# The last 128 adjacency rows are transposed on TensorE into units that stay on chip for both products

**Profiler page.** One profiled execution on the slowest core, in us unless ns is written; L12 is line 12 of the kernel. 1 busy time (PEld: TensorE's weight loads), 2 busy tenths in 40 slices (PEclk: granted clock), 3 DMA queues, 4 the chain that ended last, 5 costly groups with the idle time before them and its releaser, 6 DMA issues.

```text
span 1973.3 us, 25810 instructions
## 1 busy us (share of the span) xinstructions
PE 1916.1 (97%) x8976; PEld 873.4 (44%) x8976; DVE 1061.7 (54%) x2028; ACT 826.3 (42%) x1844; POOL 122.0 (6%) x201
## 2 busy tenths in 40 slices
PE   6999999999999999999999999999999889899997
PEld 3444444444444444444444444444444333344443
DVE  7766566666666666666666666666566310001223
ACT  1455454544555545455445454445454301001112
POOL 0000000000000000000000000000000000002333
PEclk8999999999999999999999999999999999999999
DMA  9456299999999999999999999999999999999995
GB/s 288 80 118 130 73 235 225 225 227 229 229 229 220 229 226 231 221 231 222 224 222 238 231 222 221 229 228 227 230 219 233 243 336 359 373 319 371 394 394 208
DMA packets 823859, 473.12 MB, mean 240 GB/s; under 512 B 667952, under 2 KB 675632, under 8 KB 823472
## 3 DMA queue, kind: packets, MB, share of 16 engines
q1 hardware_dynamic: 814512, 454.69, 93.3%
q10 hardware_dynamic: 9216, 16.78, 2.3%
HBM read 223.09 MB, written 94.11 MB: 161 GB/s over the span
## 4 chain that ended last, share of the span: by engine, by line
PE 88%; DMA 5%; SPq 3%; DVE 3%; ACT 1%; issue 0%; POOL 0%; ACTq 0%; POOLq 0%; DVEq 0%
PE bank L477 14%; PE bank L475 14%; PE bank L476 14%; PE bank L555 11%; PE bank L556 11%; PE bank L557 11%; PE bank L627 4%; PE bank L629 4%; PE bank L628 4%; DMA xT<-at_dram 2%; SPq L458 1%; PE bank L593 1%; DVE x_max L859 1%; DMA xv<-at_dram 1%; DMA tsp<-tsp 1%; DMA xv<-in_x 0%
## 5 line engine op out<-in xcount | busy, mean ns | idle before, releaser
L714 ACT ACTIVATE tsp<-ring 128x512 f16<-128x512 f32 x252 | 159.0, 631 | 648.4 <-DMA tsp<-tsp 648.1
L978 DVE SCALAR_TENSOR_TENSOR ring<-bank,sc,adj_in 128x512 f32<-128x512 f32 x256 | 192.3, 751 | 403.0 <-PE bank L477 397.8
L555 PE MATMUL bank<-xv,tsp 128*128 128x512 f16 x1024 | 388.9, 380 | 10.8 <-DMA tsp<-tsp 6.6
L556 PE MATMUL bank<-xv,tsp 128*128 128x512 f16 x1024 | 388.8, 380 | 0.0
L557 PE MATMUL bank<-xv,tsp 128*128 128x512 f16 x1024 | 388.7, 380 | 0.0
L475 PE MATMUL bank<-xT,gT 128*128 128x512 f16 x1024 | 388.1, 379 | 0.0
L476 PE MATMUL bank<-xT,gT 128*128 128x512 f16 x1024 | 388.1, 379 | 0.0
L477 PE MATMUL bank<-xT,gT 128*128 128x512 f16 x1024 | 388.1, 379 | 0.0
L870 DVE SCALAR_TENSOR_TENSOR tsp<-adj_in,s_a,tsp 128x512 f16<-128x512 f32 x256 | 190.8, 745 | 77.3 <-ACT tsp L722 77.1
L722 ACT ACTIVATE tsp<-adj_in,s_a 128x512 f16<-128x512 f32 x256 | 181.3, 708 | 19.2 <-DMA xT<-tsp 18.8
L706 ACT ACTIVATE ring<-ring,bias 128x512 f32<-128x512 f32 x256 | 181.6, 709 | 7.4 <-DVE bias L995 7.4
(11 more groups left out here) (165 smaller groups left out, 2072.6 us busy)
## 6 DMA issues: line engine op xcount, KB each, us to landing
adj_in<-in_adj SPq DMA_DIRECT2D x256, 256.0 KB, 3.3
at_dram<-tsp SPq DMA_DIRECT2D x248, 256.0 KB, 3.2
xv<-at_dram SPq DMA_DIRECT2D x45, 1024.0 KB, 14.6
xT<-at_dram SPq DMA_DIRECT2D x41, 1024.0 KB, 15.2
adj_in<-at_dram SPq DMA_DIRECT2D x19, 1024.0 KB, 15.4
xv<-in_x SPq DMA_DIRECT2D x8, 1024.0 KB, 13.3
g_dram<-tsp SPq DMA_DIRECT2D x32, 256.0 KB, 3.9
gT<-g_dram SPq DMA_DIRECT2D x32, 256.0 KB, 3.6
```

Source lines behind the costliest of these rows:

```text
L555: pe.matmul(dst, ah, vh, start=(kb == 0 and j == 0), stop=False)
L556: pe.matmul(dst, ah, vl, start=False, stop=False)
L714: act.activation(p_split(e)[:, 0:BANK], p, ACT.Copy, scale=P_UP).then_inc(a_p, 1)
L978: dve.scalar_tensor_tensor(t, s_bank[s % S_BANKS][:, :], col["k_l"], adj_in[:, s % AR, :], ALU.mult, ALU.add).then_inc(v_add, 1)
```

**Old kernel.**

- median of 3 runs: 1974.14 us (1973.15 to 1974.77)
- the profiled execution: 1975.07 us
- its span in the trace: 1973.3 us
- TensorE matmul busy (PE): 1916.1 us (97%)
- VectorE busy (DVE): 1061.7 us (54%)
- ScalarE busy (ACT): 826.3 us (42%)
- GpSimd busy (POOL): 122.0 us (6%)
- HBM read, written: 223.09 MB, 94.11 MB

**Task.**

```python
def _L0_gnn_ref(x, spatial_encoding, edge_encoding, Wq, bq, Wk, bk, Wv, bv):
    q = x @ Wq.T + bq
    k = x @ Wk.T + bk
    v = x @ Wv.T + bv
    scale = 1.0 / jnp.sqrt(jnp.asarray(q.shape[-1], q.dtype))
    a = q @ k.T * scale + spatial_encoding + edge_encoding
    attn = jax.nn.softmax(a, axis=-1)
    return attn @ v

def _L1_gnn_ref(x, adj, W1, b1, W2, b2):
    h = jax.nn.relu(adj @ (x @ W1) + b1)
    out = adj @ (h @ W2) + b2
    return out

x = _layernorm(x + _L0_gnn_ref(x, adj, adj, ...), axis=-1)
x = _layernorm(x + _L1_gnn_ref(x, adj, ...), axis=-1)
```

**Modification.** The pieces of adj of the last 128 rows are no longer split in fp32 row order and transposed by DMA. TensorE transposes each in four 128 x 128 blocks, as fp32 with an identity matrix, into a PSUM bank; ScalarE and VectorE scale and split from there straight into the unit's slot. These rows are not stored any more. The eight units of the last chunk are held through both products, so that seven slots rotate in the first product, and the second product begins with the last chunk as well. y is loaded in seven pieces, each ahead of the unit that has use for it. The first two full unit loads (slots 8 and 9) are issued ahead of the last x1 store and transpose.

```diff
@@ -53,18 +53,19 @@
 Z_RING = 2
 O_RING = 4
 LAST = NC - 1
-ORDER = [[LAST] + list(range(LAST)), list(range(LAST))[::-1] + [LAST]]
+ORDER = [[LAST] + list(range(LAST)), [LAST] + list(range(LAST))[::-1]]
 KEYS = [list(range(KB)), ORDER[0]]
 TAIL = NS - KB
 OUT_AT = 1
 O_AT = (4, 7, 10, 13)
 STATS_DELAY, NORM_DELAY, STORE_DELAY = 1, 5, 6
 Y_LAST = (11, 14)
+ADJ_AT = (1, 2, 4, 5, 7, 8, 10, 11)
 Y_DRAM = NT - 4
-Y_PIECES = 4
 
 
 def unit_plan():
+
 
 
     loads, holds, slot_of = [], {}, {}
@@ -78,7 +79,7 @@
                     slot_of[ic, kb] = len(loads)
                     loads.append((ic, kb, slot, after))
                 holds[conv, k, i] = slot_of[ic, kb]
-                if conv or n < UNITS - SLOTS:
+                if conv or KB <= n < UNITS - (SLOTS - KB):
                     load = slot_of.pop((ic, kb))
                     free.append((2 * (n + 1), loads[load][2]))
     return loads, holds
@@ -159,7 +160,7 @@
 
 
         psp = [tsp[:, i, :] for i in range(2)]
-        psp_tail = psp + [gT[:, i, :] for i in range(2)]
+        psp_tail = [gT[:, i, :] for i in range(2)] + psp
 
         def p_split(e):
             return psp[e % 2] if e < TAIL else psp_tail[e % 4]
@@ -194,6 +195,7 @@
         slots = [s.rearrange("p (r b n) -> p r b n", r=TW, n=P) for s in slots]
         assert len(slots) == SLOTS
         inv_h, inv_z = c_all, a_row
+        ident = flat(junk[:, :, :]).bitcast(F32)[:, 0:P]
         hs = [ring[:, i, :] for i in range(2)]
         h_split = [ring[:, 2 + i, :].bitcast(F16) for i in range(2)]
         z_f = [ring[:, 4 + i, :] for i in range(Z_RING)]
@@ -211,10 +213,12 @@
         y_bank = bank[6]
         acc_bank = bank[0:2]
         o_bank = [bank[2], bank[3], bank[7]]
-
-
-        d_small, d_bv, d_w1, d_wq, d_wk, d_wv, d_late, d_yin, d_a31 = (
-            sem(s) for s in ("d_small", "d_bv", "d_w1", "d_wq", "d_wk", "d_wv", "d_late", "d_yin", "d_a31"))
+        at_bank = bank[2:4]
+
+
+        d_small, d_bv, d_w1, d_wq, d_wk, d_wv, d_late = (
+            sem(s) for s in ("d_small", "d_bv", "d_w1", "d_wq", "d_wk", "d_wv", "d_late"))
+        d_yin = [sem(f"d_yin{i}") for i in range(Y_DRAM // TW)]
         d_x = [sem(f"d_xgroup{i}") for i in range(NT // XG)]
         d_wvt = [sem(f"d_wvt{i}") for i in range(KD)]
         d_xt = [sem(f"d_xt{i}") for i in range(XS)]
...
@@ -333,25 +338,20 @@
                     sp.wait_ge(d_ast[a % 2], 16 * (a // 2))
                 sp.dma_start_transpose(aT[a % 2].rearrange("p (b n) -> p b n", n=P), asp[a % 2]).then_inc(d_at[a % 2], 16)
 
-            def transpose_last_adj(kb):
-                a = TAIL + kb
-                sp.wait_ge(a_ah, a + 1)
-                sp.wait_ge(v_al, a + 1)
-                sp.wait_ge(p_qk, NS)
-                sp.dma_start_transpose(slots[kb][:, TW - 1, :, :], asp[a % 2]).then_inc(d_at[a % 2], 16)
-
-            def store_last_at(kb):
-                a = TAIL + kb
-                sp.wait_ge(d_at[a % 2], 16 * (a // 2 + 1))
-                sp.dma_start(at_dram[a].rearrange("p (b n) -> p b n", n=P), slots[kb][:, TW - 1, :, :]).then_inc(d_a31, 16)
-
             units_dram = at_dram.rearrange("(c r k) p n -> c k p r n", r=TW, k=KB)
 
             def load_first_unit(kb):
+                if kb < Y_DRAM // TW:
+                    sp.wait_ge(p_qk, TAIL + 2)
+                    for i in range(2):
+                        sp.wait_ge(d_y[i], 16 * len(range(i, Y_DRAM, 2)))
+                    sp.dma_start(y_hl[:, TW * kb:TW * (kb + 1), :, :].rearrange("p t two f -> p t (two f)"),
+                                 y_dram[TW * kb:TW * (kb + 1)].rearrange("t p n -> p t n")).then_inc(d_yin[kb], 16)
                 if kb < 6:
                     sp.wait_ge(p_qk, TAIL + kb + 3)
                 else:
-                    sp.wait_ge(v_al, NS - 5 + 4 * (kb - 6))
+                    sp.wait_ge(p_adj, 3 + 4 * (kb - 6))
+                    sp.wait_ge(v_al, TAIL)
                 last = TAIL - KB + kb
                 sp.wait_ge(d_ast[last % 2], 16 * (last // 2 + 1))
                 sp.dma_start(slots[kb][:, 0:TW - 1, :, :].rearrange("p r b n -> p r (b n)"), units_dram[LAST, kb][:, 0:TW - 1, :]
@@ -362,16 +362,12 @@
                 if after:
                     sp.wait_ge(p_unit, after)
                 elif slot == 8:
-                    sp.wait_ge(v_al, NS)
+                    sp.wait_ge(p_adj, KB)
+                    sp.wait_ge(v_al, TAIL)
                 else:
                     sp.wait_ge(p_pv, TAIL + slot - 8)
-                if l >= KB and slot < KB:
-                    sp.wait_ge(d_a31, 16 * KB)
-                if ic < LAST:
-                    last = KB * (TW * ic + TW - 1) + kb
-                    sp.wait_ge(d_ast[last % 2], 16 * (last // 2 + 1))
-                else:
-                    sp.wait_ge(d_a31, 16 * KB)
+                last = KB * (TW * ic + TW - 1) + kb
+                sp.wait_ge(d_ast[last % 2], 16 * (last // 2 + 1))
                 sp.dma_start(slots[slot].rearrange("p r b n -> p r (b n)"), units_dram[ic, kb]).then_inc(d_unit[slot], 16)
 
             def store_x1(j):
...
@@ -421,33 +417,23 @@
                         sp.wait_ge(a_y, j + 1)
                         sp.wait_ge(v_y, j + 1)
                         sp.dma_start(y_dram[j], y_st[:, j % 2, :, :].rearrange("p two f -> p (two f)")).then_inc(d_y[j % 2], 16)
-                if TAIL + 4 <= s < TAIL + 4 + Y_PIECES:
-                    first, end = (Y_DRAM * (s - TAIL - 4 + i) // Y_PIECES for i in range(2))
-                    sp.wait_ge(p_qk, TAIL + 2)
-                    for i in range(2):
-                        sp.wait_ge(d_y[i], 16 * len(range(i, Y_DRAM, 2)))
-                    sp.dma_start(y_hl[:, first:end, :, :].rearrange("p t two f -> p t (two f)"),
-                                 y_dram[first:end].rearrange("t p n -> p t n")).then_inc(d_yin, 16)
 
             transpose_p(TAIL - 1)
             store_at(TAIL - 1)
             for i in range(KB):
                 transpose_p(TAIL + i)
-                if i % 2:
-                    transpose_last_adj(i // 2)
-                else:
-                    load_first_unit(i // 2)
                 if i == 3:
                     store_x1(NT - 2)
-                if i == 5:
+                if i == 4:
                     transpose_x1(NT - 2)
+                if i % 2:
+                    load_first_unit(i // 2)
             for kb in range(KB // 2, KB):
-                transpose_last_adj(kb)
                 load_first_unit(kb)
+            for l in range(KB, KB + 2):
+                load_unit(l)
             store_x1(NT - 1)
             transpose_x1(NT - 1)
-            for kb in range(KB):
-                store_last_at(kb)
 
             sp.dma_start(w2_s, w2[:, :]).then_inc(d_late, 16)
             sp.dma_start(b2_row, b2.rearrange("(o d) -> o d", o=1).broadcast_to([P, D])).then_inc(d_late, 16)
@@ -458,7 +444,7 @@
                 sp.dma_start_transpose(h_blocks[:, c, :, :], h_split[c % 2]).then_inc(d_h[c % 2], 16)
 
             h_done = 0
-            for l in range(KB, len(loads)):
+            for l in range(KB + 2, len(loads)):
                 while h_done < NC and loads[l][3] > NB * (h_done + 1) + 4:
                     transpose_h(h_done)
                     h_done += 1
@@ -570,6 +556,17 @@
                 product(y_bank[:, 0:F],
                         [(x1T[:, k, :], x1T[:, KD + k, :], w1[:, 0, k, :], w1[:, 1, k, :]) for k in range(KD)]).then_inc(p_y, 1)
 
+            def adj_transposes(kb):
+                if kb == 0:
+                    pe.wait_ge(g_id, 2)
+                    pe.wait_ge(v_add, NS)
+                if kb >= 2:
+                    pe.wait_ge(v_al, TAIL + kb - 1)
+                for j in range(TW):
+                    last = pe.transpose(at_bank[kb % 2][:, P * j:P * (j + 1)],
+                                        adj_in[:, (TAIL + kb) % AR, P * j:P * (j + 1)], ident)
+                last.then_inc(p_adj, 1)
+
             for s in range(NS + LAG):
                 r, kb = divmod(s, KB)
                 if s < NS:
@@ -580,6 +577,8 @@
                     y_rows(r - 3)
                 if s >= LAG:
                     attend(s - LAG)
+                if s - NS in ADJ_AT:
+                    adj_transposes(ADJ_AT.index(s - NS))
 
 
             def o_rows(n):
@@ -592,8 +591,6 @@
                     pe.wait_ge(v_or, n - 2)
                 pe.matmul(o_bank[n % 3][:, :], z_f[k % Z_RING][:, P * i:P * (i + 1)], w2_s, start=True, stop=True).then_inc(p_o, 1)
 
-            pe.wait_ge(v_add, NS)
-            pe.wait_ge(d_yin, 16 * Y_PIECES)
             outputs = output_plan(0)
             for at in range(2 * HALVES):
                 n, b = divmod(at, NB)
@@ -610,7 +607,9 @@
                 if half == 0:
                     pe.wait_ge(d_unit[slot], 16 * sum(1 for l in loads[:load + 1] if l[2] == slot))
                     if n == 0:
-                        pe.wait_ge(d_at[kb % 2], 16 * ((TAIL + kb) // 2 + 1))
```

(45 more changed lines are left out.)

**Forecast.** The prediction took unit loads to bound the first adjacency product from about 1590 us, and TensorE the second. Its terms, 5.8 + 5.3 + 1 - 1 = 11 us, gave 1963 us, range 1953 to 1975.

**Effect.** The edit saved 0.65% of the run time.

The changed kernel took 1960.62 us (1959.37 to 1963.21, 4 runs) against 1973.79 us, a ratio of 0.9935 with a 95% interval of 0.9917 to 0.9952. A second comparison, on one chip with three of the experiments, gave 1960.36 against 1974.81 us, 0.9929 (0.9917 to 0.9942). The forecast was 1963 us. The span of the trace fell from 1973.3 to 1957.6 us.

The account below looks back on a forecast made before the run.

Parts of the forecast that it names:

- The rival: First adjacency product: gain is TensorE's 4.6 us earlier start and no lower clock after a gap; an experiments' theory, no chance given.
- Stores out of the queue: SyncE's queue, directly ahead of the first full unit load: removing eight stores of the last rows saves 5.8 us.
- Two loads ahead of the last x1 transpose: Two full unit loads, 2.7 us each at 394 GB/s, move ahead: 5.3 us of load work leaves the bound stretch.
- The x1 chain: Without the eight DMA transposes of adj, the last x1 rows finish perhaps 1 us earlier.
- The cost of 32 transposes: TensorE, ahead of the first product: 0.26 us each, 8.2 us in all; product starts perhaps 1 us later, hidden behind loads.
- New stalls from seven rotating slots: First product: seven slots rotate instead of fifteen, charged 1 us of new stalls.
- The strongest way to the other side: Seven later groups of units each stall some 2.5 us across transposes of h: 17 us, about 1980 us; slower given 0.10.

**Why the prediction was right, and where its terms were off.**

The prediction was 1963 us and faster, by 11 us; the kernel took 1960.6 us, 13.2 us less, with the ratio's interval at 0.9917 to 0.9952.

**The main cause.** The first adjacency product goes over eight chunks of eight units and is fed by a load of 1 MB per unit. From its first chunks on the DMA engines are full: 356 to 357 GB/s at a share of 1.08 in 1690 to 1710 us, before and after alike, with TensorE waiting. The last four chunks take 94.7 us before and 94.2 us after, and the second product and the rest 176.8 us in both. So the kernel ends earlier because the loads begin earlier, and by nearly as much. Two of them are issued at about 1574 us and five from 1586.6, where before all seven came from 1598.7. The eighth chunk ends 15.7 us earlier in the traces, and that lead is there to the end. With the eight stores put back ahead of the five loads, and TensorE's work untouched, those loads came 4.9 us later and the kernel took 1967.2 instead of 1960.4 us. With only the two early loads put back behind the x1 transpose the ratio to the kernel before went from 0.9929 to 0.9953, 4.7 us, although TensorE ended its first chunk 1.1 to 2.6 us earlier. The rival, that the gain is TensorE's earlier start and its closed gap with the lower clock (0.87 in 1590 to 1610 before), does not survive these two kernels.

**Stores out of the queue, forecast 5.8 us.** Right in mechanism, and about right in size: put back, they cost 6.8 us by medians and 5.4 by the spans, and took 5.0 us of issue on the queue.

**Two loads ahead of the last x1 transpose, forecast 5.3 us.** Right: 4.7 us slower with the two put back. The intervals of the two ratios overlap at their edges, so the sign is sure and the size less so.

**The x1 chain, forecast 1 us earlier.** This is the term that was badly mis-sized. The last x1 transpose was issued at 1582.90 and not at 1590.48 us, 7.6 us earlier. I had looked at the cost of the eight DMA transposes of adj and not at what stood behind them: in the kernel before, the last splits of adj on ScalarE and VectorE waited for those transposes to free their buffer, and the x1 chain stood behind the splits. The chain of waits of the kernel before has it in plain sight:

```profile
1574.32 3.09 DMA xT<-tsp
1577.43 0.57 ACT tsp L722
1578.00 3.16 DMA xT<-tsp
1581.19 0.73 ACT tsp L722
1581.94 0.75 DVE tsp L870
...
1585.92 0.76 DVE xr L1024
```

DMA transpose, split, DMA transpose, split, and only then the rows of x1 (xr). In the changed kernel the same instruction on xr stands 7.6 us earlier:

```profile
1578.35 0.76 DVE xr L1037
```

With the DMA transposes of adj put back in place of TensorE's, the stores left out and the two loads early, the kernel took 1970.5 us, 10.2 us more; the five loads were 7.9 us later, the two early ones 12 us. In that run TensorE was late too, by 8.8 us at the first chunk, and the pieces of y stood behind the DMA transposes, so the 10.2 us are the price of that whole arrangement and not of late loads alone.

**The cost of 32 transposes, forecast 8.2 us and a start 1 us later.** Wrong in size and sign. Four take 0.44 us, so all 32 take 3.5 us, and the product started 4.6 us earlier. The DMA transposes of p no longer shared the queue with those of adj; with those of adj back in the queue the product started at 1576.32 instead of 1573.33 us. The start itself mattered little: with 4.75 us of idle transposes ahead of the product, which took its start back to 1578.30 us, the kernel took 1961.3 us against 1960.4. The estimate took a quarter of a 128x512 fp32 product, whose 1.02 us include overlap with the matmul behind it: that one starts 0.86 us after it (1781.68 against 1780.82), and a quarter of this is 0.22, twice a transpose's 0.11. The factor of two is in the counts: the trace has 64 fp32 matmul records for the 32 output products (the x2 of the row) and 32 for the 32 transposes, so a record of 512 columns takes 0.43 us and one of 128 columns 0.11, which is one pace. The Trainium skill, "TensorE: Matmul & The Clock Gate", "Terms", calls its transpose mode "4× faster for FP32"; by these rows a transpose here is twice as fast as the fp32 columns of an ordinary product, not four times. The same page, "Part 4: PE-mode transpose", gives about 275 ns for one 128x128 bf16 transpose in a kernel; the 32 fp32 records here have 272 to 273 ns each, but they overlap, and back to back one costs 0.11 us.

**New stalls from seven rotating slots, forecast 1 us.** Not seen, and not excluded. With the stores put back, fifteen rotating slots gave a ratio of 0.9959 and seven gave 0.9960, but each has an interval of about 2.5 us to either side. The strongest way to the other side, that seven slots starve each chunk by 2.5 us and cost 17 us, is refuted: three chunks after the first run at 20.6 to 20.7 us without a wait, and the four behind them at the pace of the kernel before.

**The sum.** The forecast added 5.8 us for the stores, 5.3 for the two loads and 1 for the x1 chain, and took off 1 for the slots: 11 us. Had I taken the x1 chain at its 7.6 us, and nothing off for the start and the slots, the sum would have been 18.7 us, too much. By the trace the five loads came 12.05 us earlier (which already holds the x1 chain and the stores), and two of seven loads, 5.3 us of work, were out of the way: 17.4 us, of which 15.7 show in the span and 13.2 to 14.5 in the medians. Those 12.05 us are less than the stores and the x1 chain together, as the last x1 transpose now holds the queue for 2.53 us and not 1.23. Where the other 1.7 us of the 17.4 went is not shown; a small stall from the seven slots would fit. The nearness of 11 to 13.2 owes something to terms that erred in opposite ways. The parts undone one at a time cost 6.8, 4.7 and 10.2 us, 21.7 in all against the 14.5 of the same comparison, so they are not independent: the two early loads move by 12 us when the DMA transposes come back. How the rest overlaps was not tried.

**What to carry to other kernels.**

Where a stretch is bound by a stream of loads, look for what stands ahead of the stream's first load in the issuing queue, and for what each of those waits for; a whole chain of splits and transposes can be in there, as here 7.6 us behind a few transposes. Time saved on the engine that consumes the stream is worth little there (4.75 us of added TensorE work cost 1 us, and some 2.5 us of it fell into a wait that was there anyway). And a ring may be cut by half if the stream, not the ring, is the bound: ask whether the transfers in flight still fill the DMA engines. Here seven slots instead of fifteen cost too little to be measured, that is at most some 3.5 us.

**What the runs showed of the hardware beyond what was expected.**

Transposes of fp32 blocks on TensorE run back to back at 0.11 us for 128x128 (42 in 4.75 us), though each is recorded with 0.27 us. The issue time of a DMA on SyncE is not a fixed cost of the instruction: the same transpose of h shows 3.93 us at 1603 us of the changed kernel, behind two loads, and 7.87 us at 1648 us, directly behind three loads that took 8.61 us to issue. The last x1 transpose shows 1.23 us in the kernel before and 2.53 us in the changed one.

```profile
1603.13 3.93 SPq L444 DMA_TRANSPOSE xv<-ring  x1
...
1647.64 7.87 SPq L444 DMA_TRANSPOSE xv<-ring  x1
```
